# First expert of a routed feed-forward layer: indices before probabilities, and two ups in halves of 256 tokens

## The edit

The probabilities are no longer computed within the counting rounds. The first payload holds the two columns of the token's number alone, and `find_first` makes the indices. Behind `idx_all`, VectorE computes the probabilities and their payload of three columns, and `find_rest` makes `prob_all[0]`. Token blocks 2 and 3 are transposed into banks of `four` instead of `two`. The first two ups are made in halves of 256 columns: the first half of up 0 starts between the transposes of blocks 2 and 3. The loop body now begins with the down.

```diff
+        x_banks = (bank_t, bank_m, four[:, 1, :], four[:, 2, :])
...
-                if r == 0:
-                    dve.wait_ge(e_neg, 1)
-                    link(nc.vector.tensor_scalar(p_exp[:, :, :], p_exp[:, :, :], 1.0, None, ALU.add))
-                elif r == 1:
-                    link(nc.vector.reciprocal(p_sel[:, :, :], p_exp[:, :, :]))
-                elif r == 2:
-                    link(nc.vector.tensor_copy(part(2), p_sel[:, :, :]))
-                elif r == 3:
-                    link(nc.vector.tensor_tensor(p_rest[:, :, :], p_sel[:, :, :], part(2), ALU.subtract))
-                    link(nc.vector.tensor_copy(part(3), p_rest[:, :, :]))
-                elif r == 4:
-                    put(nc.vector.tensor_tensor(part(4), p_rest[:, :, :], part(3), ALU.subtract))
...
+            def first_slots():
+                got = four[:, 0, 0:2 * ST].rearrange("p (s c) -> p s c", c=2)
+                dve.wait_ge(found_ready, 1)
+                link(nc.vector.tensor_reduce(row[:, 0, :], got, AX_X, ALU.add))
+                nc.vector.tensor_scalar(idx_all[:, 0, :], row[:, 0, :], NO_TOKEN, None, ALU.add).then_inc(idx_done, 1)
+
+            def probabilities():
+                dve.wait_ge(e_neg, 1)
+                link(nc.vector.tensor_scalar(p_exp[:, :, :], p_exp[:, :, :], 1.0, None, ALU.add))
+                link(nc.vector.reciprocal(p_sel[:, :, :], p_exp[:, :, :]))
+                link(nc.vector.tensor_copy(part(2), p_sel[:, :, :]))
+                link(nc.vector.tensor_tensor(p_rest[:, :, :], p_sel[:, :, :], part(2), ALU.subtract))
+                link(nc.vector.tensor_copy(part(3), p_rest[:, :, :]))
+                link(nc.vector.tensor_tensor(part(4), p_rest[:, :, :], part(3), ALU.subtract))
+                rest = [P, UNITS, ST, PAY - 2]
+                nc.vector.tensor_tensor(pay[:, 0, :, :, 2:PAY], sel[:, 0, :, :].unsqueeze(3).broadcast_to(rest),
+                                        parts[:, 0, :, 2:PAY].unsqueeze(2).broadcast_to(rest), ALU.mult
+                                        ).then_inc(rest_done, 1)
+                got = four[:, 0, 0:(PAY - 2) * ST].rearrange("p (s c) -> p s c", c=PAY - 2)
+                dve.wait_ge(rest_ready, 1)
+                nc.vector.tensor_reduce(prob_all[:, 0, :], got, AX_X, ALU.add).then_inc(prob_done, 1)
...
-            payload(0)
+            nc.vector.tensor_tensor(pay[:, 0, :, :, 0:2], sel[:, 0, :, :].unsqueeze(3).broadcast_to(shape + [2]),
+                                    parts[:, 0, :, 0:2].unsqueeze(2).broadcast_to(shape + [2]), ALU.mult
+                                    ).then_inc(pay_done, 1)
             for a in range(0, UNITS, UNITS // QUARTERS):
                 one_hot(0, a, a + UNITS // QUARTERS)
-            slots_of(0, four[:, 0, :])
+            first_slots()
+            probabilities()
...
+            def half_term(m, half, w_part, x_part, k, start=False, stop=False):
+                w = slice(k * CW + m * P, k * CW + (m + 1) * P)
+                t = slice(half * CAP // 2, (half + 1) * CAP // 2)
+                return nc.tensor.matmul(z_ps[m][:, t], w_part[0][:, w], x_part[:, 0, k, t], start=start, stop=stop)
+
+            def first_half(m, a, b):
+                for k in range(a, b):
+                    half_term(m, 0, w_hi, xt_hi, k, start=(k == 0))
+                    half_term(m, 0, w_hi, xt_lo, k)
+                    half_term(m, 0, w_lo, xt_hi, k, stop=(k == KD - 1))
+
+            def second_half(m):
+                for k in range(KD):
+                    half_term(m, 1, w_hi, xt_hi, k, start=(k == 0))
+                    half_term(m, 1, w_lo, xt_hi, k)
+                pe.wait_ge(xt_split, ST)
+                for k in range(KD):
+                    last = half_term(m, 1, w_hi, xt_lo, k, stop=(k == KD - 1))
                 last.then_inc(z_ready, 1)
...
-            find(0, four[:, 0, :], 2)
-            idle_products(20)
-            for t in range(ST):
-                pe.wait_ge(x_gathered[t], 16)
-                transpose_tokens(t, (bank_t, bank_m, *two)[t])
-                if t < ST - 1:
-                    idle_products(2)
+            find_first()
+            idle_products(16)
+            find_rest()
+            def first_tokens(t):
+                pe.wait_ge(x_gathered[t], 16)
+                transpose_tokens(t, x_banks[t])
+
+            first_tokens(0)
+            idle_products(2)
+            first_tokens(1)
+            idle_products(2)
+            first_tokens(2)
+            pe.wait_ge(wlo_done, 1)
+            pe.wait_ge(xt_split, 2)
+            first_half(0, 0, 2)
+            first_tokens(3)
+            first_half(0, 2, KD)
+            first_half(1, 0, KD)
             pe.wait_ge(xthi_done, ST)
-            pe.wait_ge(xt_split, ST - 1)
-            up(0, 0, 0, first=True)
+            second_half(0)
+            second_half(1)
             pe.wait_ge(prob_done, 1)
 
             def expert(e, last):
                 for m in range(MT):
                     if last and m == MT - 4:
                         break
-                    if m < MT - 1:
-                        up(e, m + 1, e % 2)
-                    elif not last:
-                        pe.wait_ge(xt_split, ST * (e + 2))
-                        up(e + 1, 0, (e + 1) % 2)
                     down(e, m)
...
+                    if m + 2 < MT:
+                        up(e, m + 2, e % 2)
+                    elif not last:
+                        if m + 2 == MT:
+                            pe.wait_ge(xt_split, ST * (e + 2))
+                        up(e + 1, m + 2 - MT, (e + 1) % 2)
...
-            for m in range(MT - 3, MT):
+            for m in range(MT - 2, MT):
                 pe.wait_ge(h_split, MT * (E - 1) + m - 1)
                 up(E - 1, m, (E - 1) % 2)
```

More of the change, by code:

```diff
@@ L334, in xattn_moe_kernel @@
         found_ready = sem("found_ready")
+        rest_done = sem("rest_done")
+        rest_ready = sem("rest_ready")
         idx_done = sem("idx_done")
@@ L813, in _ @@
                 nc.scalar.activation(xt_hi[:, 0, :, t * P:(t + 1) * P],
-                                     (bank_t, bank_m, *two)[t][:, :].rearrange("p (k t) -> p k t", k=KD),
+                                     x_banks[t][:, :].rearrange("p (k t) -> p k t", k=KD),
                                      ACT.Copy).then_inc(xthi_done, 1)
@@ L1251, in next_slots @@
                                         NO_TOKEN, None, ALU.add).then_inc(idx_done, 1)
-            payload(0)
+            shape = [P, UNITS, ST]
+            link(nc.vector.tensor_tensor(sel[:, 0, :, :], s_hi[:, 0, :].unsqueeze(2).broadcast_to(shape),
+                                         cst[:, C_PLACE:C_PLACE + ST].unsqueeze(1).broadcast_to(shape),
+                                         ALU.is_equal))
+            nc.vector.tensor_tensor(pay[:, 0, :, :, 0:2], sel[:, 0, :, :].unsqueeze(3).broadcast_to(shape + [2]),
+                                    parts[:, 0, :, 0:2].unsqueeze(2).broadcast_to(shape + [2]), ALU.mult
+                                    ).then_inc(pay_done, 1)
             for a in range(0, UNITS, UNITS // QUARTERS):
                 one_hot(0, a, a + UNITS // QUARTERS)
-            slots_of(0, four[:, 0, :])
+            first_slots()
+            probabilities()
             def split_lo(e, c):
@@ L1510, in _, with find_first, find_rest, find @@
             idle_products(9)
-            def find(e, bank, idle=0):
+            def find_first():
+                pe.wait_ge(pay_done, 1)
+                for t in range(UNITS):
+                    if t % (UNITS // QUARTERS) == 0:
+                        if t:
+                            idle_products(2)
+                        pe.wait_ge(oh_done, t // (UNITS // QUARTERS) + 1)
+                    last = nc.tensor.matmul(four[:, 0, 0:2 * ST], onehot[:, t, :], pay[:, 0, t, :, 0:2],
+                                            start=(t == 0), stop=(t == UNITS - 1))
+                last.then_inc(found_ready, 1)
+            def find_rest():
+                pe.wait_ge(rest_done, 1)
+                for t in range(UNITS):
+                    last = nc.tensor.matmul(four[:, 0, 0:(PAY - 2) * ST], onehot[:, t, :], pay[:, 0, t, :, 2:PAY],
+                                            start=(t == 0), stop=(t == UNITS - 1))
+                last.then_inc(rest_ready, 1)
+            def find(e, bank):
                 pe.wait_ge(pay_done, e + 1)
@@ L1516, in find @@
                     if t % (UNITS // QUARTERS) == 0:
-                        if t:
-                            idle_products(idle)
                         pe.wait_ge(oh_done, QUARTERS * e + t // (UNITS // QUARTERS) + 1)
@@ L1530, in transpose_tokens, with up @@
                 last.then_inc(xt_ready, 1)
-            def up(e, m, parity, first=False):
+            def up(e, m, parity):
                 pe.wait_ge(wlo_done, CHUNKS * e + m // CHUNK_M + 1)
@@ L1541, in term @@
```

(9 more changed lines are left out.)

## The computation

```python
logits = flat_x @ Wg + bg
top_vals, top_idx = jax.lax.top_k(logits, TOPK)
...
probs = jax.nn.softmax(sparse, axis=-1)
for i in range(E):
    assigned = (top_idx == i).any(axis=-1)
    score = jnp.where(assigned, probs[:, i], -jnp.inf)
    sel_p, sel_idx = jax.lax.top_k(score, capacity)
    p = jnp.where(jnp.isfinite(sel_p), sel_p, 0.0)[:, None]
    tok = flat_x[sel_idx]
    h = jax.nn.gelu(tok @ W1[i], approximate=False)
    y = h @ W2[i] * p
    out = out.at[sel_idx].add(y)
```

## Where the time went without the edit

| | |
|---|---|
| Median of 3 runs | 597.75 us (597.01 to 599.29) |
| Profiled execution's own time | 598.06 us |
| Span of the profiled execution | 596.2 us |
| Mean granted TensorE clock | 0.98 |
| TensorE matmul busy | 567.0 us (95%), 2933 instructions |
| VectorE busy | 342.2 us (57%) |
| ScalarE busy | 292.4 us (49%) |
| GpSimd busy | 184.5 us (31%) |

### One profiled run, no edit

How to read it: one execution, slowest core, us unless ns; L and a number is a source line. 1 busy time by engine, 2 the same in 40 slices (tenths; PEclk the granted TensorE clock), 3 DMA queues, 4 the chain that set the end, 5 groups by cost and what they waited for, 6 DMA issues and landing times.

```text
span 596.2 us, 8893 instructions
## 1 busy us (share of the span) xinstructions
PE 567.0 (95%) x2933; PEld 403.8 (68%) x2936; DVE 342.2 (57%) x682; ACT 292.4 (49%) x451; POOL 184.5 (31%) x146
## 2 busy tenths in 40 slices
PE   8999999999997558999999999999999999999995
PEld 4445555545544325888888888888888888888884
DVE  5779999999979683534355434355534255424212
ACT  3989888788885323333334333334333334333320
POOL 8466565565632425000401500401500401500002
PEclk9999999999998859999999999999999999999998
DMA  4523433433222224422522542522542522542001
GB/s 157 195 74 124 142 110 108 142 107 107 91 90 89 100 95 141 123 90 71 187 97 88 186 149 70 180 100 86 169 168 70 181 101 81 172 170 70 1 0 71
DMA packets 49004, 67.91 MB, mean 114 GB/s; under 512 B 10960, under 2 KB 27472, under 8 KB 48976
## 3 DMA queue, kind: packets, MB, share of 16 engines
q1 hardware_dynamic: 45136, 54.97, 28.2%
q0 software_dynamic: 3840, 12.59, 6.3%
HBM read 54.77 MB, written 12.64 MB: 113 GB/s over the span
## 4 chain that ended last, share of the span: by engine, by line
PE 80%; DVE 6%; issue 5%; ACT 3%; POOL 3%; DMA 1%; POOLq 0%; DVEq 0%; ACTq 0%; SPq 0%
PE two L1541 29%; PE four L1576 10%; PE four L1574 10%; PE four L1575 10%; PE two L1364 6%; PE four L1354 5%; PE two L1379 2%; POOL rnorm L526 2%; PE four L1406 1%; PE bank_t L1399 1%; DVE junk L1126 1%; PE bank_m L1326 1%; PE bank_t L1333 1%; DVE half_sum L928 1%; PE bank_m L1341 1%
## 5 line engine op out<-in xcount | busy, mean ns | idle before, releaser
L824 ACT ACTIVATE h_f<-two 128x512 f32<-128x512 f32 x64 | 38.3, 598 | 218.8 <-PE two L1541 218.8
L1294 DVE TENSOR_TENSOR h_lo<-h_f,h_hi 128x512 fp32r<-128x512 f32 x62 | 42.7, 689 | 110.7 <-ACT h_hi L825 110.7
L1541 PE MATMUL two<-xt_hi,w_hi 128*128 (+1 forms) x256 | 101.3, 396 | 0.7 <-issue 0.7
L1541 PE MATMUL two<-xt_hi,w_lo 128*128 (+1 forms) x256 | 99.9, 390 | 0.0
L1541 PE MATMUL two<-xt_lo,w_hi 128*128 (+1 forms) x256 | 99.2, 389 | 0.0
L1576 PE MATMUL four<-w_hi,h_lo 128*128 128x512 f32 x248 | 96.5, 389 | 0.0
L1574 PE MATMUL four<-w_hi,h_hi 128*128 128x512 f32 x248 | 96.5, 389 | 0.0
L1575 PE MATMUL four<-w_lo,h_hi 128*128 128x512 f32 x248 | 96.5, 389 | 0.0
L714 ACT ACTIVATE prob<-four,rnorm 128x512 f32<-128x512 f32 x128 | 77.8, 704 | 18.3 <-POOL rnorm L526 15.1
L1263 DVE TENSOR_TENSOR w_lo<-raw,w_hi 128x2048 fp32r<-128x2048 f32 x30 | 68.7, 2290 | 23.4 <-ACT w_hi L747 23.4
L526 POOL TENSOR_TENSOR rnorm<-ss_max,power 128x8 f32<-128x8 f32 x32 | 59.2, 1851 | 42.4 <-DVE ss_max L877 28.0
(11 more groups left out here) (195 smaller groups left out, 772.2 us busy)
## 6 DMA issues: line engine op xcount, KB each, us to landing
raw<-in_L_ffn_W SPq DMA_DIRECT2D x64, 512.0 KB, 4.3
x_all<-in_x SPq DMA_DIRECT2D x16, 256.0 KB, 2.9
c_sb<-in_ctx SPq DMA_DIRECT2D x16, 256.0 KB, 3.2
out<-x_all SPq DMA_DIRECT2D x16, 256.0 KB, 2.4
x2n_dram<-x2n SPq DMA_DIRECT2D x16, 256.0 KB, 3.0
p_inv<-inv_dram SPq DMA_DIRECT2D x30, 128.0 KB, 2.9
few<-p_sum SPq DMA_DIRECT2D x60, 2.0 KB, 1.8
cst<-in_consts SPq DMA_DIRECT2D x1, 423.5 KB, 4.7
```

The costliest lines, as they stand in the source:

```text
L824: nc.scalar.activation(h_f[m % 2][:, :], z_ps[m % 2][:, :], ACT.Gelu)
L1294: nc.vector.tensor_tensor(h_lo[n][:, :], h_f[m % 2][:, :], h_hi[n][:, :].bitcast(F32), ALU.subtract).then_inc(h_split, 1)
L1541: return nc.tensor.matmul(z[:, :], w_part[c][:, w], x_k, start=start, stop=stop)
```

## Measured

New time over old: 0.9977, so close to no change.

The changed kernel takes 595.95 us (median of 20 runs) against 597.86 us for the kernel before in the same runs. The ratio is 0.9977 with a 95% interval of 0.9967 to 0.9987, so it is about 1.4 us faster (0.8 to 2.0); the two medians themselves lie 1.91 us apart, which is within that. One run of the kernel before (673.25 us) and two of the changed kernel (955.24 and 1977.74 us) were in a slow state and are not in the ratio. The profiled execution of after took 596.11 us over a span of 594.3 us; before it was 598.06 us over 596.2 us.

A forecast was written before the change was run, and what follows sets the result against it. The prediction took one serial chain from threshold search to first expert as the bound there, TensorE mostly filler, the 360 us of experts unchanged. Gains 0.5 + 0.2 - 0.2 + 0.6 = 1.1 us gave 596.6 us, range 595.2 to 598.2.

The forecast's parts named there:

- Search rounds: Threshold search, count to next threshold: without the reciprocal 0.3 us less in each of two rounds, 0.5 us in all.
- Payload: Payload between search and gather: shrinking from 320 to 128 elements takes 0.2 us less.
- A slower gather: Gather's first issue, while the probabilities keep VectorE busy for about 2.5 us: slower, 0.2 us given back.
- Halves: First two ups in 256-column products: they end about 1.4 us earlier, but the down waits for h_lo, gaining 0.6 us.
- The way to the other side: First ups: half products bound by 188 ns weight loads, first down 1.6 us later, time near 598.9 us; no separate chance.

## Afterwards

### Why the prediction was right, and which of its terms missed

The main cause of the measured 1.4 us (ratio 0.9977, 0.9967 to 0.9987) is that the serial chain between the search and the first expert got shorter, by 1.26 us in the profiled pair: 0.52 us up to the last transposes and 0.74 us in the first ups. The 357 us of experts behind it stayed the same; over seven executions they lie between 356.95 and 357.32 us, whatever was changed. The prediction said 1.1 us by the same two mechanisms; three of its four terms were off in size. That its sum came so near is in part luck: in the trace it had 0.33 us too little for the search and 0.14 us too little for the halves, took off 0.2 us that were not lost, and left out a loss of 0.47 us.

- **Search rounds.** It gave 0.5 us for taking the reciprocal and the other probability operations out of the count rounds. It was 0.83 us: 11.66 us from first to last count before, 10.83 after, and 10.84 with the index part alone. The step that failed is "0.3 us in this round, as much in the round with two operations, nearly nothing elsewhere": by the starts of the counts it was 0.32, 0.38, and 0.13 in the other three together, and the sum was wrong as well, since 0.3 and 0.3 make 0.6 and not 0.5.
- **Payload.** 0.2 us for 128 elements instead of 320: last count to first one-hot went from 4.91 to 4.71 us. Right.
- **What it left out: filler in front of the indices.** The prediction let all of this, 0.7 us by its terms, arrive at the gather. But 0.47 us of it was lost between the first one-hot and `idx_all` (3.24 to 3.71 us), so the indices were 0.56 us early and not 1.03. The products that make the indices share TensorE with idle products, nine ahead of them and three pairs among them, and those run at half clock until the clock rises. In two other executions with the same code here the clock rose 3.2 us behind the last mask operation instead of 5.5, and the indices came after 6.23 and 6.24 us instead of 6.91. With the three pairs taken out they came after 6.26 us although the clock stayed at half all the while, so it is the filler that costs and not the products themselves. How much of this a run loses depends on when its clock rises, and the 0.47 us are those of one execution: with the index part made alone and an early rise, the chain up to the first down was as short (34.69 us) as with both parts and a late rise (34.67 us). Taking two of the nine ahead away gave nothing (6.96 us), as the clock in that execution rose only after 6.0 us and the pairs took the time.
- **A slower gather.** It gave 0.2 us back because VectorE computes the probabilities while GpSimd issues the gather. Nothing was lost: the first issue takes 1.24 us both before and after, and `idx_all` to the last transposes is 9.20 and 9.24 us.
- **Halves.** It gave 0.6 us between the last transposes and the first down. It was 0.74 us (6.92 to 6.18), and 0.69 us with the halves made alone. The reason held, too: the down waits for the low part of h, 0.5 us by the waits of TensorE. With the first up finished ahead of the second, that wait was gone and the stretch was 5.70 us.
- **The way to the other side** was that half products are bound by their weight loads, 188 ns busy each, so that the first down comes 1.6 us later. It came 0.74 us earlier in its stretch. The half products start 0.12 us apart with a load before each, in the second halves with other weights each time, so a product of 256 columns hides its weight load. The Trainium skill, "TensorE: Matmul & The Clock Gate", section "LDWEIGHTS (loading the stationary operand)", gives P/1.2 ns for a load of P columns; by that page a load of 128 columns is estimated at 107 ns, which fits under the 0.12 us measured. The Trainium skill, "TensorE: Matmul & The Clock Gate", Part 3, section "The mechanism", says that loads overlap with matmuls in flight only when the row group differs. Here each product uses all 128 rows, and one after the other a load (107 ns by the estimate from the page) and a product (half of the 0.23 us between whole ones) would need about 0.22 us, again an estimate, so the measurement decides against that sentence.

What isn't shown: in device time neither part stands out alone. The index part alone gave a ratio of 0.9995 (0.9984 to 1.0006), the halves alone 1.0005 (0.9992 to 1.0019), and the 0.69 us that the second one's trace has is just outside its interval. Between executions the attention ahead of the change moves the later events by up to 1.8 us, and the clock's rise in the search moves the indices by up to 0.7 us, so the split into parts is one of traces, each a single execution.

Much of that spread goes with the granted clock. From 180 to 190 us it is 0.83 on average in six of the seven profiled executions and 1.00 in the one with the earliest first count (201.80). Of the 34 runs of the kernel before that were measured beside these parts, 16 have a mean clock of 0.980 or 0.981 and a median of 597.68 us, and 17 have 0.983 or more and 596.45 us: 1.2 us between them without any change. With the halves alone nine of twelve runs have 0.981 and a median of 597.01 us, 0.67 us below the first of these groups, as the trace has it, and only one has 0.983. This grouping was made after the fact, so it makes the 0.7 us plausible and doesn't show it.

The halves do show in one pair of device times: with the first up finished first the kernel took 595.46 us, against 596.8 us with the index part alone: 1.34 us, where the two traces differ by 1.22 us between the last transposes and the first down.

### What to carry to other kernels

Measure a short serial chain by the distance between events inside it, in both traces, before subtracting spans: here 0.6 us of the 1.9 us between the spans lay ahead of the first instruction that the change touches. When a chain gets shorter, ask which filler that never mattered now stands in front of the next event, and at which clock it runs. Splitting a product by columns to start it on early data costs little as long as its weight load still hides, as it did here at 256 columns, and what it wins ends at the next engine's latency, here Gelu and the low part.

### What the hardware showed that was not expected

The clock rose 3.2 to 6.0 us behind the same instruction in six executions, though the code up to there was nearly the same in all; in the seventh, without the pairs of filler in the find, it rose after 9.4 us. The Trainium skill, "TensorE: Matmul & The Clock Gate", section "What's actually happening", says that the activity window runs free and isn't reset by the kernel, and that the transition therefore varies by 500 ns either way. That the point varies agrees with the traces; its spread is wider here, 2.8 us over the six, and the measurement decides. Filler meant to raise the clock is therefore paid at half speed for a time that can't be planned to the microsecond: the same 16 products took 3.61 us in one execution and 5.35 us in another.
